# Second product of the experts two tiles late and laid between the first one's matmuls; shared second matrix by output columns

## Chip, cores, metric

One NeuronCore of a Trainium2 chip. The metric is the device time in microseconds (us) of one run of the whole kernel; the median of three runs stands below. The engines are TensorE (PE; its weight loads are shown as PEld), VectorE (DVE), ScalarE (ACT), GpSimd (POOL) and SyncE (SP, which issues the DMAs).

## What is computed

A block of three parts on 256 tokens of width 1024: attention over a memory of 25088 rows, causal attention with 16 heads, and a mixture of 8 experts with a shared expert. The change is in the third part:

```python
buf = jnp.zeros((E, cap, D), x.dtype).at[e, pos_c].set(xt * keep[:, None], mode='drop')
h = gelu(jnp.einsum('ecd,edf->ecf', buf, w1) + b1[:, None, :])
y = jnp.einsum('ecf,efd->ecd', h, w2) + b2[:, None, :]
a = jnp.einsum('ecr,erd->ecd', gelu(jnp.einsum('ecd,edr->ecr', buf, wd)), wu)
out = out + (y + a)[e, pos_c] * keep[:, None] * w[:, None]
...
sh = gelu(xt @ sw1 + sb1) @ sw2 + sb2 + gelu(xt @ swd) @ swu
out = out + 0.2 * sh
```

Here D = 1024, the hidden width is 4096, and an expert takes at most 40 rows for each of a token's two choices, so 80 rows (SLOTS) for both.

## The kernel before

The third part runs as 8 rounds, one for each expert (seven in a loop, the last written out). A round streams 36 pieces of weights of 1 MB, called halves here and numbered 0 to 35: 16 of w1 (`("w1", k, x)`, half x of hidden tile k, with 256 hidden columns and all 1024 rows), 16 of w2 (`("w2", k, x)`, 512 hidden rows and half x of the output columns), and 2 each of the shared matrices sw1 and sw2 (a round does one eighth of the shared expert). The table HALVES sets the order of the halves, for all engines alike. Each engine runs its own function `half(e, n)` for n = 0 to 35, and semaphores with running counts tie them together.

For precision every fp32 weight is split in two fp32r parts. SP loads half n into one of 6 raw buffers (RAW), as soon as DVE has done with half n - 6. ACT copies it to `w_hi` (L524), DVE subtracts to get `w_lo` (L867), both into one of 3 slots (SPLIT) that half n shares with half n - 3. So ACT may write half n when PE has done with half n - 3 (semaphore `w_used`), and DVE follows ACT. The 80 token rows of an expert also have two parts, side by side in `xs_hl` (160 columns).

PE's work on a half:

- w1, the **first product**: 16 "high" matmuls (L1320: weights 128x128 from `w_hi`, 160 columns move) into bank x of PSUM, and 8 "low" matmuls (L1325: weights `xs_hl`, 80 wide, 256 columns of `w_lo` move) into bank 2. The lows come out with the hidden units along the free side, so they have to be turned: ACT copies them to `a_sb` (L558), PE transposes them in four pieces for a whole tile (L1294). DVE adds up: ACT copies the high part (L560), DVE adds the second part (L876) and the turned lows (L880). Then come ACT's GELU (L566, four instructions), its high part (L570) and DVE's low part (L883): `hid_hi` and `hid_lo`.
- w2, the **second product**: 12 matmuls with 512 moving columns (L1332 eight, L1336 four), weights `hid`, into bank 4 + x, which gathers over all tiles of the round.
- sw1 and sw2 (L1347, L1366): 48 matmuls a half for sw1, 48 for the two halves of sw2.

The order of a round before: sw1, w1 of tile 0 (both halves), sw1, w1 of tile 1, then w2 of tile k - 1 after w1 of tile k, and near the end sw2 (two halves) and w2 of the last tile. So the second product is one tile late. The product of a half stands as one block on PE; a turn stands between the two w2 halves that follow. After half 9 and half 12, PE brings the expert before back to the tokens (`combine`, L1277, four matmuls each), and DVE adds these to the result (`add_expert`, L860). The shared product is added by DVE after the round (`add_shared`, L923).

## Time and profile before

| | |
|---|---|
| median of 3 runs | 1204.83 us (1204.27 to 1205.38) |
| profiled execution, its own time | 1204.73 us |
| span of its trace, first to last instruction | 1202.9 us |
| PE busy | 97% of the span |
| DVE busy, ACT busy | 77%, 68% |
| DMA | 331.7 MB, 276 GB/s over the span |

The page cuts the span in 40 slices; the granted clock of PE is at 9 tenths or more in all of them. The 8 rounds fill the span from about 310 us to the end. In the chain of waits (the work that ended last, followed back) PE holds 79% and DVE 11%. A row of the chain is: start us, length us, what; a stretch of it on PE goes from start to start, so matmuls that overlap in the pipeline are counted once. A row of the timeline is: start us, length us, engine, line, operation, tiles, shape and count, in brackets the idle time before it and what ended it; there the length goes to the modelled end, so that neighbours overlap.

### The profile page before, as it was taken

The numbers are of one execution on the slowest core, as the hardware profiler recorded it, in microseconds if no ns is written. First come the engines' busy times: TensorE is split into PE (matmuls) and PEld (weight loads), VectorE is DVE, ScalarE is ACT, GpSimd is POOL, SyncE is SP. The second block draws the span as 40 slices with busy tenths as digits, with TensorE's granted clock in tenths as the row PEclk, the third lists the DMA queues.
The fourth block names the chain that finished last, engine by engine and source line by source line (L and its number), as shares of the span: only waits on it lengthen the run. The fifth ranks groups of instructions, "written<-read, shape, count | busy, mean of one in ns | idle before, by whom it ended". The sixth has DMA issues, their size and how long they took to land.

```text
span 1202.9 us, 19781 instructions
## 1 busy us (share of the span) xinstructions
PE 1167.9 (97%) x7418; PEld 933.7 (78%) x7418; DVE 930.7 (77%) x955; ACT 815.6 (68%) x1009; POOL 2.2 (0%) x8
## 2 busy tenths in 40 slices
PE   4999999998999999999999999999999999999998
PEld 3447577777878888888879888978887897879876
DVE  5113344457799889978997999799889979997997
ACT  1110243335988688959877886889688868977894
POOL 0000000000000000000000000000000000000000
PEclk9999999999999999999999999999999999999999
DMA  7605100063699999999999999899999999999991
GB/s 256 258 1 209 71 1 1 1 210 94 232 359 377 332 306 365 374 311 325 362 371 285 354 372 346 303 355 378 324 310 366 373 300 332 371 361 303 358 369 72
DMA packets 239857, 332.15 MB, mean 276 GB/s; under 512 B 15755, under 2 KB 165598, under 8 KB 239056
## 3 DMA queue, kind: packets, MB, share of 16 engines
q1 hardware_dynamic: 239824, 331.70, 81.4%
q8 instruction: 22, 0.36, 0.1%
q14 instruction: 11, 0.09, 0.0%
HBM read 330.63 MB, written 1.05 MB: 276 GB/s over the span
## 4 chain that ended last, share of the span: by engine, by line
PE 79%; DVE 11%; issue 4%; ACT 4%; DMA 1%; DVEq 0%; SPq 0%; ACTq 0%
PE ps L1332 15%; PE ps L1320 12%; PE ps L1325 8%; PE ps L1336 8%; PE ps L1366 7%; PE ps L1347 7%; DVE w_lo L867 6%; PE ps L1232 4%; PE ps L1123 2%; PE ps L1094 2%; ACT w_hi L524 2%; PE ps L1202 1%; DVE x_sb L860 1%; PE ps L1170 1%; PE ps L1294 1%
## 5 line engine op out<-in xcount | busy, mean ns | idle before, releaser
L867 DVE TENSOR_TENSOR w_lo<-raw,w_hi 128x2048 fp32r<-128x2048 f32 x288 | 655.3, 2287 | 73.3 <-ACT w_hi L524 71.6
L524 ACT ACTIVATE w_hi<-raw 128x2048 fp32r<-128x2048 f32 x288 | 549.5, 1914 | 139.8 <-PE ps L1336 63.9
L1320 PE MATMUL ps<-xs_hl,w_hi 128*128 128x160 f32 x2048 | 322.0, 255 | 0.0
L1320 PEld LDWEIGHTS ps<-xs_hl,w_hi 128*128 128x128 f32 x2048 | 315.9, 188 | 5.2
L1325 PE MATMUL ps<-w_lo,xs_hl 128*80 128x256 f32 x1024 | 289.8, 283 | 2.5 <-DVE w_lo L867 2.5
L1325 PEld LDWEIGHTS ps<-w_lo,xs_hl 128*80 128x80 f32 x1024 | 154.7, 151 | 8.5 <-DVE w_lo L867 5.3
L1332 PE MATMUL ps<-w_hi,hid_hi 128*80 128x512 f32 x512 | 141.0, 397 | 0.0
L1336 PE MATMUL ps<-w_lo,hid_hi 128*80 128x512 f32 x512 | 138.5, 391 | 0.0
L1332 PE MATMUL ps<-w_hi,hid_lo 128*80 128x512 f32 x512 | 138.2, 391 | 0.0
L1336 PEld LDWEIGHTS ps<-w_lo,hid_hi 128*80 128x80 f32 x512 | 75.6, 148 | 41.9
L1332 PEld LDWEIGHTS ps<-w_hi,hid_lo 128*80 128x80 f32 x512 | 75.4, 148 | 42.1 <-DVE hid_lo L883 1.6
L1332 PEld LDWEIGHTS ps<-w_hi,hid_hi 128*80 128x80 f32 x512 | 68.0, 149 | 24.5
L566 ACT ACTIVATE late<-late,b_e 128x80 f32<-128x80 f32 x256 | 70.7, 347 | 8.5 <-DVE late L880 8.5
L558 ACT ACTIVATE late<-ps 80x512 f32<-80x512 f32 x64 | 37.4, 584 | 10.1 <-PE ps L1320 10.1
L792 DVE TENSOR_REDUCE s_max<-ps 128x1 f32<-128x128 f32 x16 | 4.7, 292 | 49.2 <-PE ps L1203 49.2
L1347 PE MATMUL ps<-hT_hi,w_hi 128*128 128x256 f32 x256 | 36.8, 286 | 0.0
L880 DVE TENSOR_TENSOR late<-late,ps 128x320 f32<-128x320 f32 x64 | 30.8, 481 | 7.5 <-PE ps L1294 7.5
L1347 PE MATMUL ps<-hT_hi,w_lo 128*128 128x256 f32 x256 | 36.0, 283 | 0.0
L1347 PE MATMUL ps<-hT_lo,w_hi 128*128 128x256 f32 x256 | 35.9, 283 | 0.0
L1366 PE MATMUL ps<-w_hi,shid_hi 128*128 128x512 f32 x128 | 34.3, 390 | 0.0
L1294 PEld LDWEIGHTS ps<-cst,late 80*128 80x128 f32 x256 | 26.8, 141 | 9.7
L1366 PE MATMUL ps<-w_hi,shid_lo 128*128 128x512 f32 x128 | 34.2, 389 | 0.0
(250 smaller groups left out, 1296.9 us busy)
## 6 DMA issues: line engine op xcount, KB each, us to landing
raw<-in_L_ffn_w_dram SPq DMA_DIRECT2D x256, 1024.0 KB, 6.8
raw<-in_L_ffn_sw_dram SPq DMA_DIRECT2D x32, 1024.0 KB, 7.8
ring<-in_L_attn_Wout_dram SPq DMA_DIRECT2D x4, 2048.0 KB, 15.7
ring<-in_ctx_dram SPq DMA_DIRECT2D x2, 2048.0 KB, 9.3
ring<-in_L_attn_Wkvb_dram SPq DMA_DIRECT2D x1, 4096.0 KB, 24.2
ring<-in_L_attn_Wqb_dram SPq DMA_DIRECT2D x1, 3072.0 KB, 17.4
late<-in_L_ffn_wu_dram SPq DMA_DIRECT2D x24, 128.0 KB
arena<-in_L_attn_Wkva_dram SPq DMA_DIRECT2D x1, 1280.0 KB, 16.3
```

What stands on the lines that cost most here:

```text
L524: nc.scalar.activation(w_s[0][:, n % SPLIT, :], raw[:, n % RAW, :], ACT.Copy).then_inc(w_hi_done, 1)
L558: nc.scalar.activation(a_sb, ps[0:SLOTS, 2, :], ACT.Copy).then_inc(a_copied, 1)
L566: last = nc.scalar.activation(hid[:, j, :], hid[:, j, :], ACT.Gelu, bias=b1_e[:, 4 * k + j:4 * k + j + 1])
L867: nc.vector.tensor_tensor(w_s[1][:, n % SPLIT, :], raw[:, n % RAW, :], w_s[0][:, n % SPLIT, :].bitcast(F32), ALU.subtract).then_inc(w_lo_d ...
L1232: last = mm(ps[:, 2 * t + a, :], attn_s[part][:, g % 2, t * P:(t + 1) * P], wout_s[wpart][:, g % 2, a * HALF:(a + 1) * HALF], start=(g == ...
L1294: last = turn(turned[:, j, :], a_sb[:, j * P:(j + 1) * P], ident[0:SLOTS, 0:SLOTS])
L1320: last = mm(two_parts[:, x, j].rearrange("p h s -> p (h s)"), hi[:, c, j * P:(j + 1) * P], xs_hl[:, c].rearrange("p h s -> p (h s)"), star ...
L1325: mm(ps[0:SLOTS, 2, x * TOK:(x + 1) * TOK], xs_hl[:, i // 2, 0, :], lo[:, i // 2, :], start=(i == 0), stop=(i == 2 * NC - 2))
L1332: mm(ps[0:SLOTS, 4 + x, :], hid_s[part][:, k % 2, j, :], hi[:, j, :], start=(k == 0 and j == 0 and part == 0), stop=False)
L1336: last = mm(ps[0:SLOTS, 4 + x, :], hid_s[0][:, k % 2, j, :], lo[:, j, :], start=False, stop=False)
L1347: last = mm(ps[:, 6 + x, j * TOK:(j + 1) * TOK], w[:, c, j * P:(j + 1) * P], hT_s[act_part][:, c, :], start=(c == 0 and act_part == 0 and ...
L1366: last = mm(ps[:, S_BANKS[r], :], shid_s[part][:, 2 * x + j, (r // 2) * P:(r // 2 + 1) * P], w[:, j, (r % 2) * HALF:(r % 2 + 1) * HALF], s ...
```

## The change

The table of halves has a new order (left number = n): 0 sw1; 1, 2 w1 of tile 0; 3 sw1; 4, 5 w1 of tile 1; then 12 **pairs**, each a w2 half followed by a w1 half: (6,7), (8,9), (10,11), (12,13), then 14 sw2, then (15,16), (17,18), (19,20), (21,22), then 23 sw2, then (24,25), (26,27), (28,29), (30,31); last 32 to 35, the w2 halves of tiles 6 and 7. "Pair 13" below is the pair whose w1 half is 13. The second product is thus two tiles late.

In a pair, PE lays the 12 matmuls of w2 between the first 8 highs of w1, and the other 8 highs alternate with the 8 lows (`pair`). A fourth matmul form takes the place of the transposes: `add_low` multiplies ACT's copy of the lows (`a_r`, now by halves) with an identity and gathers into the bank of the highs, two for a w1 half. DVE then makes one TENSOR_REDUCE of bank x per w1 half (the two parts side by side), in place of ACT's copy and two additions a tile. `w_used` is joined by `w_hi_used`, which lets ACT write the next `w_hi` before PE is through with `w_lo`. The sw2 halves are cut by output columns, each with its own `add_shared` two halves later.

```diff
+HALVES = [("s1", 0, 0), ("w1", 0, 0), ("w1", 0, 1), ("s1", 0, 1), ("w1", 1, 0), ("w1", 1, 1)]
+for p in range(2 * STEPS - 4):
+    if p in (4, 8):
+        HALVES.append(("s2", 0, p // 4 - 1))
+    HALVES += [("w2", p // 2, p % 2), ("w1", p // 2 + 2, p % 2)]
+HALVES += [("w2", k, x) for k in (STEPS - 2, STEPS - 1) for x in range(2)]
...
+COPY_AT = {(k, x): n + 2 for k, x, n in W1_AT}
+SUM_AT = {(k, x): 4 if k == 0 else n + (2 if (k, x) in ((1, 0), (STEPS - 1, 1)) else 3) for k, x, n in W1_AT}
+GELU_AT = {(k, x): 5 if k == 0 else n + (4 - x if k == STEPS - 1 else 5) for k, x, n in W1_AT}
+COMBINE = 7
...
-            return sw2.rearrange("(s x j p) d -> s x p j d", x=2, j=2, p=P)[bass.ds(e, 1), x].rearrange("a p j d -> (a p) j d")
+            return sw2.rearrange("(s j p) (x d) -> s x p j d", x=2, j=4, p=P)[bass.ds(e, 1), x].rearrange("a p j d -> (a p) j d")
```

On ACT, in `half`:

```diff
-                act.wait_ge(w_used, at + 1)
+                act.wait_ge(w_hi_used, at + 1)
+                    act.wait_ge(w_lo_done, at + 1 - SPLIT)
-                if n == 34:
+                if n == 30:
                     act.wait_ge(wub_in, 80 * e + 80)
+                    if n == COPY_AT[k, x]:
+                        act.wait_ge(w_used, NHALF * e + w1_at + 1 + SPLIT)
+                        act.wait_ge(a_turned, 2 * (STEPS * e + k) + x + 1)
+                        nc.scalar.activation(a_r[:, :], ps[0:SLOTS, 2 + x, 0:TOK], ACT.Copy).then_inc(a_copied, 1)
+                    if n == GELU_AT[k, x]:
+                        act.wait_ge(parts_added, 2 * (STEPS * e + k) + x + 3)
+                        for j in range(2 * x, 2 * x + 2):
```

On DVE, in `half`:

```diff
+                dve.wait_ge(w_used, at + 1)
                 dve.wait_ge(w_hi_done, at + 1)
+                    if n == SUM_AT[k, x]:
+                        dve.wait_ge(hid_ready, STEPS * e + k + 1)
+                        dve.wait_ge(a_turned, 2 * (STEPS * e + k) + x + 2)
+                        nc.vector.tensor_reduce(hid_q[:, x], two_parts[:, x].rearrange("p j h s -> p j s h"), X, ALU.add)\
+                            .then_inc(parts_added, 1)
-                if n in (29, 31):
+                if n in (12, 13):
                     dve.wait_ge(shid_hi_done, e + 1)
+                for x in range(2):
+                    if n == AT["s2", 0, x] + 2:
+                        add_shared(e, x)
                 if n == COMBINE + 2:
                     add_expert(e, (0, 1))
-                if n == COMBINE + 5:
+                if n == COMBINE + 4:
                     add_expert(e, (2, 3))
```

On POOL, once ahead of the rounds:

```diff
+            nc.gpsimd.tensor_copy(ident_r[:, :], ident[0:SLOTS, 0:SLOTS]).then_inc(pads_set, 1)
```

On PE, new functions (`high`, `low` and `output` issue one matmul each of the first product's two kinds and of the second product):

```diff
+            def add_low(e, q, x, j):
+                if j == 0:
+                    pe.wait_ge(a_copied, 2 * (STEPS * e + q) + x + 1)
+                last = mm(two_parts[:, x, j, 0, :], a_r[:, j * P:(j + 1) * P], ident_r[:, :], start=False, stop=True,
+                          skip_group_check=True)
+                if j == 1:
+                    last.then_inc(a_turned, 1)
+            def pair(e, n):
+                k2, x = HALVES[n - 1][1:]
+                k = HALVES[n][1]
+                if x == 0:
+                    pe.wait_ge(hid_hi_done, STEPS * e + k2 + 1)
...
+                pe.wait_ge(w_hi_done, NHALF * e + n)
+                for j in range(2):
+                    output(e, n - 1, j, 0, 0)
+                pe.wait_ge(w_hi_done, NHALF * e + n + 1)
+                pe.wait_ge(parts_added, 2 * (STEPS * e + k) + x + 1)
+                for j in range(2):
+                    high(e, n, j)
+                    output(e, n - 1, 2 + j, 0, 0)
+                if x == 0:
+                    pe.wait_ge(hid_ready, STEPS * e + k2 + 2)
                 for j in range(4):
+                    high(e, n, 2 + j)
+                    last = output(e, n - 1, j, 1, 0)
+                last.then_inc(w_hi_used, 1)
+                pe.wait_ge(w_lo_done, NHALF * e + n)
+                for j in range(2):
+                    high(e, n, 6 + j)
+                    output(e, n - 1, j, 0, 1)
+                for j in range(2):
+                    if HALVES[n - 2][0] == "w1":
+                        add_low(e, k - 1 + x, 1 - x, j)
+                    last = output(e, n - 1, 2 + j, 0, 1)
+                last.then_inc(w_used, 1)
+                pe.wait_ge(w_lo_done, NHALF * e + n + 1)
+                for c in range(NC):
+                    last_high = high(e, n, NC + c)
+                    last = low(e, n, c)
+                last_high.then_inc(w_hi_used, 1)
+                last.then_inc(w_used, 1)
...
```

In the last round the weights of the shared adapter are loaded after half 0 in place of half 4, and split in half 10 in place of half 20.

How the order stands on the engines, at three places. First PE, in the loop over the rounds. Before, the second and third products of a w2 half, its turn, the next w2 half and the start of the w1 half that follows (`cst` is the table with the identity, `late` holds `a_sb` there):

```order
L1332 MATMUL ps<-w_hi,hid_lo 80x512 x4
L1336 MATMUL ps<-w_lo,hid_hi 80x512 x4
L1294 MATMUL ps<-cst,late 128x80 x4
L1314 REGISTER_ALU
L1332 MATMUL ps<-w_hi,hid_hi 80x512 x4
L1332 MATMUL ps<-w_hi,hid_lo 80x512 x4
L1336 MATMUL ps<-w_lo,hid_hi 80x512 x4
L1314 REGISTER_ALU
L1317 REGISTER_ALU
L1320 MATMUL ps<-xs_hl,w_hi 128x160
L1325 MATMUL ps<-w_lo,xs_hl 80x256
L1320 MATMUL ps<-xs_hl,w_hi 128x160 x2
```

and now, the last third of the w2 half of a pair with the highs (L1326), the two `add_low` (L1312) and the first lows (L1333):

```order
L1326 MATMUL ps<-xs_hl,w_hi 128x160
L1339 MATMUL ps<-w_lo,hid_hi 80x512
L1312 MATMUL ps<-ident_r,a_r 128x80
L1339 MATMUL ps<-w_lo,hid_hi 80x512
L1312 MATMUL ps<-ident_r,a_r 128x80
L1339 MATMUL ps<-w_lo,hid_hi 80x512
L1326 MATMUL ps<-xs_hl,w_hi 128x160
L1333 MATMUL ps<-w_lo,xs_hl 80x256
L1326 MATMUL ps<-xs_hl,w_hi 128x160
```

No two highs stand next to each other any more. Second DVE, in the early halves of a round, around the second `add_expert` (L860 before, L875 now; `x_sb` is the result). Before:

```order
L860 SCALAR_TENSOR_TENSOR x_sb<-ps,tok_w_e,x_sb 128x512
L858 REGISTER_ALU
L860 SCALAR_TENSOR_TENSOR x_sb<-ps,tok_w_e,x_sb 128x512
L914 REGISTER_ALU
L914 COPY tok_w_e<-tok_w 128x2
L915 ISA
L915 COPY ct_e<-late 80x256
L866 REGISTER_ALU
L867 TENSOR_TENSOR w_lo<-raw,w_hi 128x2048
L876 TENSOR_TENSOR late<-late,ps 128x320
```

and now, in halves 11 and 12:

```order
L875 SCALAR_TENSOR_TENSOR x_sb<-ps,tok_w_e,x_sb 128x512
L873 REGISTER_ALU
L875 SCALAR_TENSOR_TENSOR x_sb<-ps,tok_w_e,x_sb 128x512
L940 REGISTER_ALU
L940 COPY tok_w_e<-tok_w 128x2
L941 ISA
L941 COPY ct_e<-late 80x256
L889 REGISTER_ALU
L891 TENSOR_TENSOR w_lo<-raw,w_hi 128x2048
L905 REGISTER_ALU
L906 TENSOR_REDUCE late<-ps 128x160
L911 TENSOR_TENSOR shid_lo<-late,shid_hi 128x512
```

The reduce of half 9 now stands behind the `add_expert` and behind `w_lo` of half 12, and a low part of the shared hidden units (L911) comes behind it. Third ACT, around a GELU. Before:

```order
L524 ACTIVATE w_hi<-raw 128x2048
L564 REGISTER_ALU
L566 ACTIVATE late<-late,b_e 128x80 x4
L570 ACTIVATE hid_hi<-late 128x320
L523 REGISTER_ALU
L524 ACTIVATE w_hi<-raw 128x2048
L557 REGISTER_ALU
L558 ACTIVATE late<-ps 80x512
L560 ACTIVATE late<-ps 128x320
```

and now, in half 18 (after the first sw2 half) and the start of half 19:

```order
L537 ACTIVATE w_hi<-raw 128x2048
L570 REGISTER_ALU
L571 ISA
L572 ACTIVATE a_r<-ps 80x256
L577 REGISTER_ALU
L579 ACTIVATE late<-late,b_e 128x80 x2
L584 REGISTER_ALU
L585 ACTIVATE hid_hi<-late 128x320
L537 ACTIVATE w_hi<-raw 128x2048
```

The copy of the lows, a GELU and `hid_hi` now all stand ahead of `w_hi` of half 19.

## Rows read from the trace of the kernel before

**Rows 1.** The page, busy time of each engine.

```profile
PE 1167.9 (97%) x7418; PEld 933.7 (78%) x7418; DVE 930.7 (77%) x955; ACT 815.6 (68%) x1009; POOL 2.2 (0%) x8
```

**Rows 2.** The chain of waits, longest pieces: sw2 of two rounds that follow.

```profile
505.72 10.89 PE ps L1366 x48
...
617.61 10.89 PE ps L1366 x48
```

**Rows 3.** The chain, 330 to 395 us: two w2 halves and two w1 halves.

```profile
356.23 1.83 PE ps L1332 x8
...
358.99 0.28 PE ps L1294 x4
...
362.10 0.12 PE ps L1325
362.22 0.18 PE ps L1320 x2
...
366.84 1.83 PE ps L1332 x8
```

**Rows 4.** The timeline of PE: the start of a w1 half.

```profile
439.28 0.24 PE L1320 MATMUL ps<-xs_hl,w_hi 128*128 128x160 f32 x1
439.36 0.28 PE L1325 MATMUL ps<-w_lo,xs_hl 128*80 128x256 f32 x1
439.47 0.35 PE L1320 MATMUL ps<-xs_hl,w_hi 128*128 128x160 f32 x2
439.66 0.28 PE L1325 MATMUL ps<-w_lo,xs_hl 128*80 128x256 f32 x1
```

**Rows 5.** The waits, whole span: in total us, how often, longest.

```profile
PEld ps L1325 <- DVE w_lo L867: 5.3, 12, 1.4
...
PE ps L1325 <- DVE w_lo L867: 2.5, 8, 1.3
```

**Rows 6.** Groups of instructions on DVE: count, busy us, mean ns, idle before.

```profile
L793 DVE TENSOR_REDUCE s_max<-ps 128x1 f32<-128x256 f32 x16 | 6.6, 415 | 0.0
```

**Rows 7.** The timeline of DVE, early halves of a round.

```profile
451.27 4.49 DVE L867 TENSOR_TENSOR w_lo<-raw,w_hi 128x2048 fp32r<-128x2048 f32 x2
455.67 0.48 DVE L883 TENSOR_TENSOR hid_lo<-late,hid_hi 128x320 fp32r<-128x320 f32 x1
456.07 1.40 DVE L860 SCALAR_TENSOR_TENSOR x_sb<-ps,tok_w_e,x_sb 128x512 f32<-128x512 f32 x2
...
458.02 2.28 DVE L867 TENSOR_TENSOR w_lo<-raw,w_hi 128x2048 fp32r<-128x2048 f32 x1
```

**Rows 8.** The timeline of ACT, 436 to 446 us and 505 to 512 us.

```profile
441.30 1.10 ACT L566 ACTIVATE late<-late,b_e 128x80 f32<-128x80 f32 x4
442.43 0.47 ACT L570 ACTIVATE hid_hi<-late 128x320 fp32r<-128x320 f32 x1
442.81 1.90 ACT L524 ACTIVATE w_hi<-raw 128x2048 fp32r<-128x2048 f32 x1
...
445.09 0.42 ACT L560 ACTIVATE late<-ps 128x320 f32<-128x320 f32 x1
445.41 1.91 ACT L524 ACTIVATE w_hi<-raw 128x2048 fp32r<-128x2048 f32 x1
...
508.15 1.06 ACT L550 ACTIVATE wub_st<-late 98x1024 fp32r<-98x1024 f32 x1
```

**Rows 9.** The timeline of all engines, and the chain: how fast a wait ends.

```profile
450.90 0.24 PE L1320 MATMUL ps<-xs_hl,w_hi 128*128 128x160 f32 x1
...
451.10 1.92 ACT L524 ACTIVATE w_hi<-raw 128x2048 fp32r<-128x2048 f32 x1 [1.12 <-PE ps L1336]
...
460.70 2.21 DVE w_lo L867
...
462.96 0.34 PE ps L1325
```

**Rows 10.** Windows: busy us of each engine, granted clock, DMA share, GB/s.

```profile
490.00:500.00 10.00, 10.00 (x75) 8.24 (x74) 10.00 (x7) 9.00 (x11) 0.00 (x0) 1.00 1.04 399
```

More of the change, by code:

```diff
@@ new lines, in low, with output @@
+            def low(e, n, c):
+                kind, k, x = HALVES[n]
+                return mm(ps[0:SLOTS, 2 + x, 0:TOK], xs_hl[:, c, 0, :], half_view(w_s[1][:, n % SPLIT, :], n)[:, c, :],
+                          start=(c == 0), stop=(c == NC - 1))
+            def output(e, n, j, part, weight):
+                kind, k, x = HALVES[n]
+                return mm(ps[0:SLOTS, 4 + x, :], hid_s[part][:, k % 2, j, :],
+                          half_view(w_s[weight][:, n % SPLIT, :], n)[:, j, :],
+                          start=(k == 0 and j == 0 and part == 0 and weight == 0), stop=False)
@@ new lines, in half @@
+                if n in PAIRED:
+                    pair(e, n)
+                elif kind == "w1":
+                    pe.wait_ge(w_hi_done, NHALF * e + n + 1)
+                    pe.wait_ge(parts_added, 2 * (STEPS * e + k) + x + 1)
+                    if k == 0:
+                        pe.wait_ge(combT_ready, x + 1)
+                    for c in range(NC):
+                        high(e, n, 2 * c)
+                        last_high = high(e, n, 2 * c + 1)
+                        if c == 0:
+                            pe.wait_ge(w_lo_done, NHALF * e + n + 1)
+                        last = low(e, n, c)
+                    last_high.then_inc(w_hi_used, 1)
+                    last.then_inc(w_used, 1)
+                elif kind == "w2":
+                    if x == 0:
+                        pe.wait_ge(hid_hi_done, STEPS * e + k + 1)
+                    pe.wait_ge(w_hi_done, NHALF * e + n + 1)
+                    for j in range(4):
+                        output(e, n, j, 0, 0)
+                    if x == 0:
+                        pe.wait_ge(hid_ready, STEPS * e + k + 2)
+                    for j in range(4):
+                        last = output(e, n, j, 1, 0)
+                    last.then_inc(w_hi_used, 1)
+                    if n == AT["w1", STEPS - 1, 1] + 1:
+                        add_lows(e, STEPS - 1, 1)
@@ L1353, in half @@
+                    if last_round:
                         pe.wait_ge(swub_stacked, 2)
                         pe.wait_ge(pads_set, 4)
[L1355 to L1368 removed]
@@ L1369, in half @@
-                last.then_inc(w_used, 1)
-                for q in range(1, STEPS):
-                    if n == FIRST_HALF["w1", q] + 2:
-                        turn_lows(e, q)
+                        for t in range(NT):
+                            last = mm(ps[:, 6 + t, :], gs_st[:, t * P:(t + 1) * P], wub_st[:, x, :], start=True, stop=False)
+                        if x == 1:
+                            last.then_inc(swub_used, 1)
+                    for part in range(2):
+                        for j in range(4):
+                            for t in range(NT):
+                                last = mm(ps[:, 6 + t, :], shid_s[part][:, j, t * P:(t + 1) * P], hi[:, j, :],
+                                          start=(part == 0 and j == 0 and not last_round), stop=False)
@@ new lines, in half @@
+                    last.then_inc(w_hi_used, 1)
+                    add_lows(e, 3 if x == 0 else 5, 1)
+                    pe.wait_ge(w_lo_done, NHALF * e + n + 1)
+                    for j in range(4):
+                        for t in range(NT):
+                            last = mm(ps[:, 6 + t, :], shid_s[0][:, j, t * P:(t + 1) * P], lo[:, j, :], start=False,
+                                      stop=(j == 3))
+                    last.then_inc(w_used, 1)
+                if HALVES[n - 1][0] == "w1" and kind == "w1" and n not in PAIRED:
+                    add_lows(e, k, 0)
```

173 lines of the change are left out of this document (69 added, 104 removed).

## The prediction

> **What bounds the kernel now.** I read the engines' shares first: PE is busy for 97% of the span, no other engine for more than 78% [rows 1]. A busy share alone doesn't bound anything, so I went to the chain of waits and looked for its period. The sw2 block of 10.89 us comes again after 617.61 - 505.72 = 111.89 us [rows 2]; eight such rounds are about 895 us of the 1202.9. Within a round the chain is PE almost without a break. In the stretch where one w1 and one w2 half take turns, two of each need 366.84 - 356.23 = 10.61 us [rows 3], so 5.305 us a couple. What PE waits for in its w1 blocks is little: matmuls waited 2.5 us for `w_lo` in the whole span, weight loads 5.3 us, part of that under running matmuls [rows 5]. Over eight rounds that is 0.3 to 0.7 us a round; I take 0.5. So a round is its list of matmuls, at the pace at which PE can take them, and only a shorter list or a faster pace helps. But DVE is close behind. A `w_lo` occupies it for 4.49 - 2.28 = 2.2 us when another follows at once [rows 7], and a couple has two of them and one and a half additions of 0.40 (456.07 - 455.67): 5.0 of the 5.3 us.
>
> **What the change removes: the pace of the highs.** At the start of a w1 half, one high stands alone between wider matmuls: from its start to that of the low behind it 439.36 - 439.28 = 0.08 us pass. Then two highs follow each other, and they take 439.66 - 439.47 = 0.19 us [rows 4]; the chain has 0.18 to 0.19 for every two, and 0.12 for a low [rows 3]. So the second of two highs costs 0.11 and a lone one 0.075 to 0.08. After the change no high of a pair follows a high: eight stand before a 512-column matmul, eight before a low. I take 0.0925 before and 0.075 after: 16 x 0.0175 = 0.28 us a pair, 12 x 0.28 = **3.4 us a round**. The w1 halves of tiles 0 and 1 keep their order and gain nothing. A pair is then 5.305 - 0.28 = 5.03 us.
>
> The rule that speaks against it: the Trainium skill, "TensorE: Matmul & The Clock Gate", section "Back-to-back issue gap", says that in a stream of weight loads and matmuls a matmul of 128 columns takes about 81 ns, more than its columns alone would. By it a high of 160 columns can't fall below that; the gain would be at most 16 x 0.0115 = 0.18 us a pair, an estimate, and the sum about 1206 in place of 1196. The lone high at 0.08 in the trace allows both, so this is weighed as a rival.
>
> **Edits that cost PE nothing new.** Four transposes a tile (0.28 us [rows 3]) become four identity matmuls of the same 80 columns; I book them even. The bounds are 0 and the 0.12 of a low, so -0.28 to +0.2 us a tile. sw2 has 48 matmuls of 512 columns as before. Its DMA rows are half as long, so like those of w2; loads run six halves ahead, some 18 us, and 36 MB in 111 us is 340 GB/s where the trace reaches 399 in a busy stretch [rows 10]. If that cover were gone, ACT would wait for `raw`. The order of the loads in SP's queue stays; those behind `wub_stacked` come free earlier. The copy on POOL is one small one before the rounds; POOL does 2.2 us of work in all [rows 1].
>
> **What the change adds: waits on DVE and ACT.** In a pair, highs begin after two w2 matmuls, 0.46 us in, and need the bank of the half two pairs ago of the same x reduced. The price of that reduce is in no row. Below: a reduce of 256 elements takes 0.415 [rows 6]; the new one reads 320. Above: it does the work of two additions of 0.48 [rows 7], so 0.96. I take 0.48, nearest to the reduce row at 64 elements more, and 0.40 where DVE goes straight on, as from `hid_lo` to the next. For a release I take 0.2 us from PE's next matmul to ACT (451.10 - 450.90) and 0.1 from DVE to PE (462.96 against 460.70 + 2.21) [rows 9]. Four places then come late in each round:
>
> - Pair 7: the reduce waits for the `add_low` just before it: 0.2 + 0.48 + 0.1 - 0.46 = 0.3 us.
> - Pair 13: DVE falls behind. From the start of that reduce to the reduce that pair 13 needs, its queue holds 4 reduces (3 x 0.40 + 0.48), six `w_lo` (13.2), a `hid_lo` (0.40), two additions of an expert (1.40), and two more with the copies behind them (458.02 - 456.07 = 1.95): 18.6, with the release 18.7. PE needs 0.6 for pair 7's wait, 4.6 for the rest of it, 5.03 for each of pairs 9 and 11, twice 0.92 for `combine` (four of 0.23 [rows 3]) and 0.46: 17.5. So 1.2 us late. Before, the same additions lay in a stretch with more PE work.
> - Pairs 20 and 29: behind an sw2 half the GELU is one half later, ahead of the next `w_hi`. From the end of pair 16: release 0.2, copy of the lows 0.3 (445.41 - 445.09 for 320 columns, now 256), GELU and `hid_hi` 0.25 + 0.38 + 0.38, `w_hi` 1.9 [rows 8], `w_lo` 2.2, reduce 0.48, release 0.1: 6.2 us. PE is there after 5.03 + 0.46 = 5.5. Late by 0.7 each.
> - Pair 31: the adapter's split, moved to half 30, puts 1.06 us [rows 8] and two small copies ahead of `w_hi` of half 31. The 0.7 lost in pair 29 has given ACT nearly that much room; 0.1 is left.
>
> Elsewhere pair, DVE and ACT are within 0.1 of each other: DVE needs 2 x 2.2 + 0.4 + 0.2 = 5.0 us a pair. Sum of the new waits: **3.0 us a round**. Behind a waiting PE stand both products; behind a late reduce on DVE stands the next `w_lo`, which has about 1 us to spare.
>
> **The sum.** 111.9 - 0.5 (old waits, gone or replaced) - 3.4 + 3.0 = 111.0 us a round, 0.9 less; eight rounds 7 us. In the last round the shared adapter's split moves to half 10, into the stretch where DVE is late; it cost some 1 us as well where it was, and I count 1 us of gain at most. The profiled execution took 1204.73 us, 0.1 from the median of 1204.83: 1204.7 - 8.2 = **1196.5 us**. A measurement of this kernel can tell 0.2%, 2.4 us.
>
> **Rivals.**
>
> - *The waits are covered* (20%). The sums for pairs 13, 20 and 29 rest on DVE's order, and each has slack I may have missed. Without the new waits a round is 108.0: 3.9 x 8 = 31 us less, 1173; with half of them 1185. For it: spreading sw2 lets DVE catch up twice. Against it: the queue of 18.6 us is fixed by the order.
> - *The pace of the highs changes by half only* (12%). Then 1.7 us a round, and with PE slower the waits shrink to some 2.4: 112.1, no change, 1203 to 1207. For it: the lone high at 0.08 is one row of two digits. The rule above, of the Trainium skill, ends here.
> - *Slower: the reduce is dear* (13%). Every 0.1 us more on the reduce delays pair 13 by 0.4, pairs 7, 20 and 29 by 0.1 each: 0.7 a round. From 0.62 on the gain is gone; at 0.8 a round is 111.0 + 2.2 = 113.2, 1214; at 0.96 DVE needs 5.5 us a pair and sets the pace, above 1220. For it: no row shows a reduce with many results and a step between the two that it adds. Against it: 160 results of two are the same 320 reads. The Trainium skill, "VectorE: DVE Perf Modes", section "Rules for kernel authors", calls `tensor_reduce` the slowest DVE operation on a hot path; by that rule the gain of one instruction for three would be lost, and this rival holds. The row of 0.415 does not bear it out.
> - *Slower: the highs keep their pace* (3%): only waits come, some 1.5 us after PE's longer pairs, 1212.
>
> **Chances.** My forecast, 1188 to 1202, has 52%. Faster by over 0.2%: forecast and covered waits, 0.72. Within 0.2%: 0.12. Slower: 0.16. The range takes half of the covered case and the reduce up to some 0.75 us: 1182 to 1208.
>
> **What will show it.** Starts in a pair: a high then 0.075 to 0.08 to the next matmul; 0.11 would be wrong. The period of the rounds 111.0. TENSOR_REDUCE with a mean of 480 ns. PE's waits for DVE some 24 us in the span, at pairs 13, 20 and 29; if they are at other places, or ACT waits for `raw`, my reasons are wrong even at the right time.

## The result, and the profile after

The changed kernel takes **1212.62 us** in the median (nine runs, 1211.04 to 1222.55) against 1205.38 for the kernel before on the same chip: ratio 1.008, 95% interval [1.0052, 1.0108]. It is slower by 7 us. The forecast was 1196.5, the range 1182 to 1208.

Seven of the nine runs lie between 1211.0 and 1213.2, two at 1222.3 and 1222.6. The profiled execution is one of those two: 1222.31 us, span 1220.5. Of its extra 10 us, 8 are one stop of PE, shown first, because it came back in the experiments. Another 1.5 were lost in the last round: there PE waits 2.2 us at pair 13, and behind it the granted clock is 0.50 (1.2 of 2.4 GHz) between 1142 and 1145 us; q0 below has the same wait without that fall. From the page of the changed kernel, the shares of the engines, the group of the new reduce, and the packets of PE's instructions (packets, MB, share):

```profile
PE 1159.5 (95%) x7418; PEld 946.8 (78%) x7418; DVE 933.6 (76%) x955; ACT 806.1 (66%) x1009; POOL 2.4 (0%) x9
...
L906 DVE TENSOR_REDUCE late<-ps 128x160 f32<-128x320 f32 x128 | 62.2, 486 | 29.4 <-PE ps L1312 25.5
...
q8 instruction: 31, 0.51, 0.2%
```

PE has fallen from 97% [rows 1] to 95%: with the same 7418 matmuls it now waits. The reduce costs 486 ns; 480 was the forecast. The packets are 31, in place of 22 in the kernel before. The timeline of the changed kernel around the stop:

```profile
646.52 0.30 PEld L1326 LDWEIGHTS ps<-xs_hl,w_hi 128*128 128x128 f32 x2
...
652.92 0.50 PEld L1326 LDWEIGHTS ps<-xs_hl,w_hi 128*128 128x128 f32 x2 [6.03 <-issue]
652.96 0.69 PE L1326 MATMUL ps<-xs_hl,w_hi 128*128 128x160 f32 x2 [5.86 <-issue]
```

"issue" means that PE waited for nothing that this view shows; p1 below shows what held it. The round in which this happens takes 120.9 us, its neighbours 112.85, so a stop costs 8.1: six of waiting, and two because behind the pause the granted clock is 0.50 (1.2 of 2.4 GHz; 653 to 656 us). The other rounds are what the median is made of. Their PE timeline, first the pace, then the places where the reduces and `w_lo` come late:

```profile
470.28 0.23 PE L1326 MATMUL ps<-xs_hl,w_hi 128*128 128x160 f32 x1
470.35 0.39 PE L1339 MATMUL ps<-w_hi,hid_lo 128*80 128x512 f32 x1
470.58 0.23 PE L1326 MATMUL ps<-xs_hl,w_hi 128*128 128x160 f32 x1
...
434.83 0.67 PE L1339 MATMUL ps<-w_hi,hid_hi 128*80 128x512 f32 x2
435.58 0.34 PE L1326 MATMUL ps<-xs_hl,w_hi 128*128 128x160 f32 x1
435.76 0.39 PE L1339 MATMUL ps<-w_hi,hid_hi 128*80 128x512 f32 x1
...
452.22 0.63 PE L1339 MATMUL ps<-w_hi,hid_hi 128*80 128x512 f32 x2
453.87 0.34 PE L1326 MATMUL ps<-xs_hl,w_hi 128*128 128x160 f32 x1 [1.02 <-DVE late L906]
454.05 0.39 PE L1339 MATMUL ps<-w_hi,hid_hi 128*80 128x512 f32 x1
...
474.24 0.63 PE L1339 MATMUL ps<-w_hi,hid_hi 128*80 128x512 f32 x2
475.53 0.34 PE L1326 MATMUL ps<-xs_hl,w_hi 128*128 128x160 f32 x1 [0.67 <-DVE late L906]
...
500.94 0.63 PE L1339 MATMUL ps<-w_hi,hid_hi 128*80 128x512 f32 x2
502.23 0.34 PE L1326 MATMUL ps<-xs_hl,w_hi 128*128 128x160 f32 x1 [0.67 <-DVE late L906]
...
510.28 0.43 PE L1339 MATMUL ps<-w_lo,hid_hi 128*80 128x512 f32 x1
510.87 0.34 PE L1326 MATMUL ps<-xs_hl,w_hi 128*128 128x160 f32 x1 [0.16 <-DVE w_lo L891]
...
566.72 0.34 PE L1326 MATMUL ps<-xs_hl,w_hi 128*128 128x160 f32 x1 [1.03 <-DVE late L906]
```

Read it by starts. A high is followed after 0.07 us (470.28 to 470.35), where [rows 4] had 0.19 for two: the pace came. The same high of pair 13 stands at 453.87 and 566.72, so a round is 112.85 us, against 111.89 [rows 2]. Between two matmuls of 512 columns and the high behind them 0.46 us should pass. It is 1.65 at pair 13 (452.22 to 453.87), 1.29 at pairs 20 and 29, 0.75 at pair 7, and 0.59 in place of 0.23 inside pair 31. So 1.19, 0.83, 0.83, 0.29 and 0.36 us of waiting. Behind each wait the first high takes 0.18 (453.87 to 454.05) in place of 0.07. In the stream a high's weights are loaded ahead of it, under the matmul before: the load for the high at 470.28 starts at 470.05. Behind the wait the load starts with the high at 453.87, and the next one only at 453.98. The waits of the weight loads for that reduce, in us, how often, longest, in the changed kernel; in the kernel before DVE's `w_lo` held them for 5.3 [rows 5]:

```profile
PEld ps L1326 <- DVE late L906: 30.5, 28, 1.5
```

The wait inside pair 31 is for the `w_lo` of half 31, and ACT is not what makes it late: its `w_hi` is ready at 507.23. DVE's timeline:

```profile
507.01 0.23 DVE L924 TENSOR_TENSOR ga_st<-late,ga_st 32x80 fp32r<-32x80 f32 x1
507.27 1.22 DVE L929 TENSOR_TENSOR wub_st<-late,wub_st 33x1024 fp32r<-33x1024 f32 x1
508.52 4.50 DVE L891 TENSOR_TENSOR w_lo<-raw,w_hi 128x2048 fp32r<-128x2048 f32 x2
```

DVE's own part of the adapter's split stands ahead of it.

The ledger of one round, from the starts of all its matmuls, against the forecast:

| step of the forecast | forecast | measured |
|---|---|---|
| highs, faster pace | -3.4 | -3.4 |
| old waits gone | -0.5 | -0.7 |
| new waits at pairs 7, 13, 20, 29, 31 | +3.0 | +4.0 |
| four identity matmuls a tile for four transposes | 0 | +0.5 |
| many differences under 0.1 each | none | +0.6 |
| a round | -0.9 (111.0) | +1.0 (112.85) |

Eight rounds at 0.96 make 7.7 us; the medians differ by 7.2. The last round is no better than the others: from its second sw1 half to the end it takes 110.0 us in q0, which has the changed kernel's order and no stop, against 109.0 before.

### The profile page after: what moved, and what is told of

Read it like the earlier page. It is cut to its first block, busy times and chain, and to the rows that moved or that the text cites. A ratio compares the mean times of both kernels' runs of the same rounds, so it can differ in the third digit from the quotient of the medians.

```text
span 1220.5 us, 20650 instructions
## 1 busy us (share of the span) xinstructions
PE 1159.5 (95%) x7418; PEld 946.8 (78%) x7418; DVE 933.6 (76%) x955; ACT 806.1 (66%) x1009; POOL 2.4 (0%) x9
## 4 chain that ended last, share of the span: by engine, by line
PE 76%; DVE 8%; ACT 8%; issue 7%; DMA 1%; DVEq 0%; SPq 0%; ACTq 0%
PE ps L1339 20%; PE ps L1326 11%; PE ps L1333 7%; PE ps L1440 7%; ACT w_hi L537 5%; PE ps L1462 5%; PE ps L1248 4%; DVE w_lo L891 4%; PE ps L1469 3%; PE ps L1139 2%; PE ps L1110 2%; DVE late L906 2%; PE ps L1218 1%; PE ps L1186 1%; PE ps L1203 1%
## 5 line engine op out<-in xcount | busy, mean ns | idle before, releaser
L1326 PE MATMUL ps<-xs_hl,w_hi 128*128 128x160 f32 x2048 | 419.5, 245 | 28.4 <-DVE late L906 20.4
L1326 PEld LDWEIGHTS ps<-xs_hl,w_hi 128*128 128x128 f32 x2048 | 369.0, 190 | 55.9 <-DVE late L906 30.5
L1333 PE MATMUL ps<-w_lo,xs_hl 128*80 128x256 f32 x1024 | 228.6, 281 | 0.0
L1339 PE MATMUL ps<-w_hi,hid_lo 128*80 128x512 f32 x512 | 161.4, 396 | 0.0
L1339 PE MATMUL ps<-w_lo,hid_hi 128*80 128x512 f32 x512 | 159.1, 406 | 0.0
L1333 PEld LDWEIGHTS ps<-w_lo,xs_hl 128*80 128x80 f32 x1024 | 153.5, 150 | 3.6
L572 ACT ACTIVATE a_r<-ps 80x256 fp32r<-80x256 f32 x128 | 48.8, 381 | 79.0 <-PE ps L1333 64.5
L906 DVE TENSOR_REDUCE late<-ps 128x160 f32<-128x320 f32 x128 | 62.2, 486 | 29.4 <-PE ps L1312 25.5
L1312 PEld LDWEIGHTS ps<-ident_r,a_r 80*128 80x128 f32 x256 | 47.2, 191 | 2.3
L1312 PE MATMUL ps<-ident_r,a_r 80*128 80x80 f32 x256 | 47.6, 216 | 0.0
L1440 PEld LDWEIGHTS ps<-hT_hi,w_hi 128*128 128x128 f32 x256 | 33.2, 190 | 0.9
## 6 DMA issues: line engine op xcount, KB each, us to landing
ring<-in_L_attn_Wqb_dram SPq DMA_DIRECT2D x1, 3072.0 KB, 17.5
```

What stands on the lines that cost most here:

```text
L572: nc.scalar.activation(a_r[:, :], ps[0:SLOTS, 2 + x, 0:TOK], ACT.Copy).then_inc(a_copied, 1)
L906: nc.vector.tensor_reduce(hid_q[:, x], two_parts[:, x].rearrange("p j h s -> p j s h"), X, ALU.add)\
L1312: last = mm(two_parts[:, x, j, 0, :], a_r[:, j * P:(j + 1) * P], ident_r[:, :], start=False, stop=True, skip_group_check=True)
L1326: return mm(two_parts[:, x, j].rearrange("p h s -> p (h s)"), half_view(w_s[0][:, n % SPLIT, :], n)[:, c, j * P:(j + 1) * P], xs_hl[:, c]. ...
L1333: return mm(ps[0:SLOTS, 2 + x, 0:TOK], xs_hl[:, c, 0, :], half_view(w_s[1][:, n % SPLIT, :], n)[:, c, :], start=(c == 0), stop=(c == NC - 1))
L1339: return mm(ps[0:SLOTS, 4 + x, :], hid_s[part][:, k % 2, j, :], half_view(w_s[weight][:, n % SPLIT, :], n)[:, j, :], start=(k == 0 and j = ...
```

## The experiments

All times are medians, all ratios are to the kernel before on the same chip; that of e2 is of its three shortest runs. "Round" is the time between the first `w_hi` of one round and of the next.

| run | us | ratio, interval | round |
|---|---|---|---|
| e2 additions later | 1226.29 | 1.0105 [1.0054, 1.0156] | 112.6 |
| e3 GELU earlier | 1201.49 | 0.9993 [0.9976, 1.001] | 111.2 |
| e4 highs later | 1254.37 | 1.0415 [1.0401, 1.0428] | 119.6 |
| e5 blocks | 1278.11 | 1.061 [1.0596, 1.0624] | 123.0 |
| p1 waits in the loop | 1260.96 | 1.0473 [1.0457, 1.0489] | 120.8 |
| p2 e4, loop moved | 1218.12 | 1.0115 [1.01, 1.0131] | 112.1 |
| p3 e3, split at 32, loop moved | 1214.59 | 1.0086 [1.0073, 1.01] | 111.6 |
| p4 all, loop moved | 1212.88 | 1.0069 [1.0055, 1.0082] | 111.5 |
| q0 shorter loop | 1211.40 | 1.0062 [1.0048, 1.0075] | 112.8 |
| q4 e3, split at 26 | 1194.63 | 0.9921 [0.9907, 0.9934] | 110.5 |
| q1 q4, e2 and e4 | 1190.06 | 0.9882 [0.9866, 0.9897] | 110.1 |
| q2 q1, shid_lo on POOL | 1199.45 | 0.9963 [0.995, 0.9977] | 111.3 |
| q5 q1, DVE reordered | 1180.97 | 0.9804 [0.979, 0.9817] | 108.9 |
| q6 q1 without shid_lo | 1186.60 | 0.9845 [0.9832, 0.9859] | 109.5 |

The theory at the start: every wait of PE has one chain behind it, each can be shortened by itself, and what the change gains in pace then shows. The rival: DVE has too much to do once PE is faster, and a wait that is removed comes back elsewhere.

### Four single edits: e2, e3, e4, e5

```diff
-                if n == COMBINE + 4:
+                if n == COMBINE + 5:
                     add_expert(e, (2, 3))
```

> Of the changed kernel only one line moves: the second pair of additions of an expert's product, with the two copies behind them, stands on DVE one half later (slot 12 in place of 11), so behind the reduce for which pair 13 waits instead of ahead of it. Theory (the reduce is late because of what stands ahead of it in DVE's queue): 1.95 us leave that queue, the wait of 1.19 us at pair 13 with its 0.10 of restart is gone in each round, a round falls from 112.85 to 111.6 us, the time to about 1202. Rival (DVE is short of time in this stretch as a whole, and whatever stands first, something is late): the wait appears at the w_lo or the reduce behind it, or in front of the sw2 half at 14, and the time stays at 1209 to 1213.

A round fell by 0.25 us, not by 1.25. The wait at the first high of pair 13 is gone and another stands 4 us later in the same pair. DVE's timeline in e2, and PE behind it:

```profile
787.72 0.48 DVE L906 TENSOR_REDUCE late<-ps 128x160 f32<-128x320 f32 x1
788.12 0.68 DVE L911 TENSOR_TENSOR shid_lo<-late,shid_hi 128x512 fp32r<-128x512 f32 x1
788.72 1.40 DVE L875 SCALAR_TENSOR_TENSOR x_sb<-ps,tok_w_e,x_sb 128x512 f32<-128x512 f32 x2
790.32 0.17 DVE L940 COPY tok_w_e<-tok_w 128x2 f32 x1 [0.19 <-DVE x_sb L875]
790.47 0.29 DVE L941 CAST ct_e<-late 80x256 fp32r x1
790.67 2.28 DVE L891 TENSOR_TENSOR w_lo<-raw,w_hi 128x2048 fp32r<-128x2048 f32 x1
...
793.01 0.34 PE L1326 MATMUL ps<-xs_hl,w_hi 128*128 128x160 f32 x1 [0.75 <-DVE w_lo L891]
```

The reduce is now early (787.72), but `shid_lo`, the additions and the copies stand between it and the `w_lo` of half 13, which PE needs for its lows. So far the rival fits. The median of 1226 is no measure of this: two of the six runs took 1209.4, the others 1224.9 to 1236.6. That is 15.5 to 27.2 us higher, what two or three stops cost; the trace of e2 is of a run without one, so this is not shown.

```diff
-GELU_AT = {... n + (4 - x if k == STEPS - 1 else 5) ...}
+GELU_AT = {... n + (4 - x if k == STEPS - 1 else 4 if (k, x) in ((3, 1), (5, 1)) else 5) ...}
```

> Of the changed kernel the GELU, hid_hi and hid_lo of the two tiles that stand behind an sw2 half (tiles 3 and 5) come one half earlier: in halves 17 and 26 in place of 18 and 27. Theory (pairs 20 and 29 wait because ACT does GELU and hid_hi ahead of the w_hi of halves 19 and 28, so the w_lo and the reduce behind it are late): the two waits of 0.84 us with 0.10 of restart each are gone, 1.9 us a round, 1212.6 - 15 = about 1198. Rival (hid_lo now stands ahead of the w_lo of half 18, and DVE has no time to spare): a wait for w_lo of some 0.4 us appears in pairs 18 and 27, and half of the gain is left, 1204 to 1208.

The waits of pairs 20 and 29 are gone and none stands in pairs 18 and 27. Half a microsecond came back at pair 31, where the adapter's split on ACT stands ahead of a `w_hi`: 0.88 us of waiting there, for ACT. A round is 111.2, 1.6 less. Seven of twelve runs took 1199.9 to 1201.5, five 1207.8 to 1208.5: the stop again.

```diff
-                for j in range(2):
+                for j in range(4):
                     output(e, n - 1, j, 0, 0)
...
-                for j in range(2):
-                    high(e, n, j)
-                    output(e, n - 1, 2 + j, 0, 0)
```

(e4; the eight highs then alternate with the eight matmuls that follow.)

> Of the changed kernel only PE's order inside a pair moves: the highs begin behind four matmuls of w2 in place of two, and run to the last of them; still no high follows a high. Theory (the waits are for the reduce, at the first high of a pair): each shrinks by the 0.46 us of two more matmuls of 512 columns, pair 7 by 0.25, pair 13 by 0.46, pairs 20 and 29 by 0.46 each, pair 31 by 0.36: 2.0 us a round, 1212.6 - 16 = about 1197. Rival (what is late is not the reduce but the whole of DVE, w_lo too): PE waits the same at w_lo a little later, and the time stays within 4 us of 1212.6.

```diff
-                    high(e, n, 2 + j)
-                    last = output(e, n - 1, j, 1, 0)
+                    last = output(e, n - 1, j, 1, 0)
...
+                    high(e, n, 2 * c)
+                    last_high = high(e, n, 2 * c + 1)
+                    last = low(e, n, c)
```

(e5)

> Of the changed kernel PE's order inside a pair alone is undone: the w2 half as a block of 12, then the w1 half as high, high, low. All else (slots on ACT and DVE, sw2 spread, the reduce) stays. Theory (the change of PE's order brings both the gain and the waits): highs cost 0.0925 again, 3.4 us a round more; but the first high comes 2.3 us later, so that the reduce is never waited for and 4.0 of the 4.9 us of waits go: 112.85 + 3.4 - 4.0 = 112.2 us a round, 1205 to 1209. Rival A (the waits come from the slots and the spread sw2, wherever the highs stand): about 116 us a round, 1238. Rival B (the highs' pace in the changed kernel is no gain of the order): 109 us a round, 1180.

Both missed by 50 to 70 us, and by the same thing: in every round from the second to the seventh PE stops for 5 to 6 us behind the first w1 half, waiting for "issue" as above, and the pages show 76 packets of instructions. 76 is 22 and six times 9. Apart from the stop, e4 did a third of what was expected (p2 shows its round without it): the waits of pairs 20 and 29 fell from 0.83 to 0.31, that of pair 13 to 0.93, and that of pair 31 grew to 0.75. In e5 highs cost 0.11 for every second one again (a pair without a wait takes 5.33 us, in the changed kernel 5.03), yet PE waited still: 1.0 at pair 13, 0.4 at 20 and 29, 1.1 at 31, for `w_lo`. So neither pure case of e5 held: with the highs 2.3 us later most of the lateness on DVE is still there.

### The stop: p1, p2, q0

The loop of the rounds holds 1637 instructions of PE in the compiled program before, 1640 after (e2 and e3 too), 1646 in e4 and 1658 in e5; between two jumps back the traces show 1634, 1638, 1644 and 1656. In the order of these numbers the stop came in no execution, some, and all.

```diff
+                if n == NHALF - 1:
+                    for _ in range(12):
+                        pe.wait_ge(pads_set, 4)
```

> Of the changed kernel nothing moves; PE's loop gets 12 waits on a count that was reached long before, six instructions more (the loop holds 1646 in place of 1640; 1637 in the kernel before). It takes no work away and adds none. Theory (in e4 and e5 PE stopped near 6 us at one place of each round because its loop's instructions were fetched again, and that depends on how many the loop holds): PE stops behind the first w1 half in all six rounds that follow a jump back, the page shows 76 packets of PE's instructions in place of 22, each stop costs some 8 us with the lower clock behind it, 1212 + 49 = about 1260. Rival (the stops in e4 and e5 came from the order of PE's matmuls, which changes what the other engines and the loads do): no stop, 1212 to 1214.

It came as expected, 1260.96 us. The page's row of packets of p1:

```profile
q8 instruction: 76, 1.25, 0.4%
```

The timeline of p1, at the first of its six stops:

```profile
425.94 0.69 PE L1326 MATMUL ps<-xs_hl,w_hi 128*128 128x160 f32 x2 [5.63 <-issue]
```

Its windows (PE, PEld, DVE, ACT, POOL, granted clock, DMA share, GB/s):

```profile
420.00:430.00 10.00, 4.37 (x25) 4.20 (x25) 2.29 (x1) 2.18 (x2) 0.00 (x0) 0.69 1.06 361
```

Six instructions that do nothing cost 49 us. During the stop the loads go on at 361 GB/s. What holds PE is the jump back at the end of its loop (ns shortest, median and longest of the seven executions of the branch), in the kernel before and in p1:

```profile
L1421 PEldq COMPARE_BRANCH  x7: 83/215/233, 418.4 to 1089.7; - x7
...
L1524 PEldq COMPARE_BRANCH  x7: 83/7013/7268, 418.5 to 1143.8; - x7
```

The shortest, 0.08 us, is the last, which leaves the loop. The six that jump take some 0.22 us in the kernel before and 7.0 to 7.3 in p1; in the changed kernel five take 0.22 to 0.24 and one, at 645.2, takes 7.33. With nine packets of instructions for each long jump, it is PE's code that is missing, not data.

```diff
+            for _ in range(392):
+                pe.wait_ge(consts_in, 16)
```

(p2: e4 and this, ahead of the rounds; two waits make one instruction.)

> e4 (highs two matmuls later) with 196 instructions more in PE's program far ahead of the rounds, where PE has nothing to do (392 waits on a count that was reached). The loop itself is that of e4 to the instruction, but stands 196 places later. Theory (what matters is where the loop lies against the 16 KB packets of 256 instructions: its end stands 0.70 into a packet in e4, 0.68 in the changed kernel, 0.67 before, and now 0.47): no stop, 22 to 24 packets, a round of 111.5 us and 1253 - 49 = about 1204. Rival (the size alone decides): the stop in each round stays, 1250 or more.

The packets fell to 23 and no round has a stop, with the loop of e4 unchanged to the instruction: where the loop lies decides, not its length alone. The time is 1218 and not 1204, because the 196 instructions were not free where I put them: the first `w_hi` starts at 280.8 us in place of 269.0. I had taken PE for idle there, from its wait of 9.8 us for DVE. Without that the kernel is at about 1206, and its round of 112.1 (111.5 expected) is what e4 gains without the stop: 0.7 us.

```diff
-                    pe.wait_ge(combT_ready, 4)
...
-                    pe.wait_ge(pads_set, 4)
...
-                pe.wait_ge(y_ready, e + 1)
```

(q0, with `combT_ready` waited for once ahead of the loop.)

> The changed kernel with a few waits of PE taken out of the loop that other waits on the same engine imply (combT_ready waited for once ahead of the rounds, pads_set, and a second wait for y_ready and ct_ready): the loop holds 1636 instructions in place of 1640, and ends five places earlier in its 16 KB packet; the kernel before ends three places earlier still. The order of all work stays. Theory (stops come from where the loop ends in a packet): no stop in any run, 22 to 23 packets, 1211 to 1213 in every run. Rival (the stops of the changed kernel, two of nine runs, have another cause): some runs at 1220 or more.

1211.1 to 1212.2 in all five runs, 22 packets. Five runs could be luck, as seven of nine had no stop before; but the 29 runs of the six q kernels all lie within 2.3 us of the shortest of their kernel. Counted in packets of 256 instructions (the figure of the page of the Trainium skill cited below), the loop's last instruction stands at place 166 before, about 169 in the six q kernels (no stop in any of them), 174 in the changed kernel (some executions), 180 and 192 in e4, p1 and e5 (every round), 120 in p2. The differences between these places are also those of the instructions that the traces show up to the first jump; where a packet begins is taken from the compiled program. The Trainium skill, "Runtime: NRT & Kernel Launch", section "Instruction fetch mechanics", states that PE's instruction memory holds 128 KiB, 2048 instructions, and is refilled in blocks of 16 KiB, 256 instructions; a taken branch to a target outside the current two blocks would force a fetch. The sizes agree with packets of 16 KB in the trace. The last statement does not: the kernel before jumps back over more than six packets in each round, and fetches nothing until the last, with jumps of 0.22 us: its trace has no packet between 402.5 and 1091.8 us. That the block fetched ahead throws out one that the loop needs again is my reading, and an argued one; no run here shows the memory itself.

### The waits one by one: p3, p4, q4, q1

p3 and p4 carry p2's 196 instructions, and their 11 us.

```diff
-                if n == 30:
+                if n == 32:
```

(p3: with e3. Four places, ACT's and DVE's part of the split of `ga` and `wub`.)

> e3 (GELU of tiles 3 and 5 one half earlier) with the split of the adapter's wub and ga at half 32 in place of 30, and the 196 instructions ahead of the rounds. Theory (pair 31 waits because ACT does the adapter's split ahead of the w_hi of half 31): its wait, 0.88 us with 0.10 of restart in e3, is gone, a round of 110.3 us, and no run has a stop: 1201 - 8 = about 1193, all runs within 2 us. Rival (ACT or DVE late whatever stands there: the wait goes to the w2 halves 32 to 35): 1199 to 1202.

The rival held: pair 31 waits no more, but PE waits at half 34 for `hid_hi` and `hid_lo` of the last tile, 0.41 and 0.23 us by the waits, about 1 us a round in all. A round of 111.6 is no better than e3's.

> All together: an expert's second pair of additions one half later (e2), GELU of tiles 3 and 5 one half earlier (e3), highs two matmuls later (e4), the adapter's split at half 32, and the 196 instructions ahead of the rounds. Theory (each wait has its own cause): pairs 20 and 29 1.9 us a round, pair 31 0.5, pair 7 0.25, pair 13 from 1.3 to some 0.6: 112.85 - 3.3 = about 109.5 us a round, 1212 - 27 = 1185. Rival (DVE is short of time as a whole, so PE waits for w_lo instead): 1193 or more, no better than the kernel with GELU and split alone.

111.5 a round, so no better than p3: the rival again, for two reasons, the split at 32 and the `w_lo` of half 13 as in e2.

q4 is q0 with e3 and the split at half 26 (the same four places).

> q0 with GELU of tiles 3 and 5 one half earlier (as e3) and the adapter's split at half 26, behind the second sw2 half, in place of 30. At half 32 it only moved the wait to the w2 halves. Theory (behind an sw2 half ACT has 1.4 us free): the waits of pairs 20, 29 and 31 are gone without a new one, a round of 110.2 us, 1212 - 21 = about 1191. Rival (its part on DVE, 1.45 us, delays the w_lo of half 27 and all behind it, and pair 29 waits again): 1197 to 1201.

110.5 a round, 1194.63, between the two: behind the second sw2 half ACT and DVE do have the room. 0.2 us of waiting is left at pair 29, and pairs 7 and 13 wait as before. q1 adds e4 and e2; PE's wait for `hid_ready` also stands one high later there:

> q4 with the highs two matmuls later in a pair (as e4) and the second pair of an expert's additions one half later (as e2). Theory: the 0.25 us at pair 7 go, and of the 1.3 at pair 13 some 0.5 to 1.1 appear at pair 16: a round of 109.5 to 109.9 us, 1186 to 1189. Rival (highs that stand later need their weights and w_lo no later, so nothing but the place of the wait changes): as q4, 1191.

1190.06 and 110.1 a round, a little above what was expected: one wait is left, PE for the `w_lo` of half 13 in each round. The two timelines of q1:

```profile
448.40 0.48 DVE L906 TENSOR_REDUCE late<-ps 128x160 f32<-128x320 f32 x1
448.80 0.68 DVE L911 TENSOR_TENSOR shid_lo<-late,shid_hi 128x512 fp32r<-128x512 f32 x1
449.40 1.40 DVE L875 SCALAR_TENSOR_TENSOR x_sb<-ps,tok_w_e,x_sb 128x512 f32<-128x512 f32 x2
...
451.35 2.29 DVE L891 TENSOR_TENSOR w_lo<-raw,w_hi 128x2048 fp32r<-128x2048 f32 x1
...
453.69 0.34 PE L1326 MATMUL ps<-xs_hl,w_hi 128*128 128x160 f32 x1 [0.94 <-DVE w_lo L891]
```

### Sum or order: q2, q6, q5

```diff
+            def shared_lo(e):
+                pool.wait_ge(shid_hi_done, e + 1)
+                nc.gpsimd.tensor_tensor(shid_s[1][:, :, :], shid[:, :, :], shid_s[0][:, :, :].bitcast(F32),
+                                        ALU.subtract).then_inc(shid_ready, 1)
```

> q1 with the shared expert's shid_lo taken from DVE (two of 0.60 us in halves 12 and 13) and given to POOL, as one instruction. Theory (in the stretch of pairs 9 to 16 DVE is short of time, so that moving work about only moves the wait, and only less work for DVE takes it away): the wait at pair 13 or 16 is gone, 0.5 to 1.2 us a round, so 4 to 10 us under q1, 1179 to 1184. Rival (the wait comes from the order of the reduce and the w_lo, not from DVE's sum): as q1. If POOL's work slows DVE beside it, w_lo is longer than 2.285 us in that stretch.

It became 9 us slower than q1. The timelines of POOL and DVE in q2:

```profile
771.34 3.94 POOL L1050 TENSOR_TENSOR shid_lo<-late,shid_hi 128x1024 fp32r<-128x1024 f32 x1 [107.37 <-ACT shid_hi L567]
...
773.33 4.09 DVE L891 TENSOR_TENSOR w_lo<-raw,w_hi 128x2048 fp32r<-128x2048 f32 x1
```

POOL ends at 775.28, 1.95 us into a `w_lo` that takes 4.09 in place of 2.28. DVE lost 1.8 us for the 1.2 that it was spared. PE now waits 1.04 us for a reduce at pair 11 as well, and at pair 13 as long as in q1 (1.14). The Trainium skill, "SBUF — State Buffer", section "Who interferes with whom", states that a DVE instruction with two inputs in SBUF contends with a GpSimd instruction that reads SBUF, and that the later one blocks. The trace agrees: the `w_lo` that began before POOL (770.73, 2.29 us) lost nothing. So q2 does not tell sum from order; the next two do.

> q1 without shid_lo: the two subtractions of 0.60 us are left out and shid_lo is set to zero once ahead of the rounds (so the shared expert's product lacks its low part; PE does the same matmuls). Theory of the sum: 1.2 us less for DVE a round, the wait of 1.24 us is gone, 1190 - 9 = 1181. Theory of the order: only the first of the two stands ahead of the w_lo of half 13, so the wait falls by 0.6 us, 1185 to 1186.

```diff
-                if n in (12, 13):
+                if n == COMBINE + 6:
+                    add_expert(e, (2, 3))
+                if n == 13:
...
-                if n == COMBINE + 5:
-                    add_expert(e, (2, 3))
+                if n == COMBINE + 7:
                     dve.wait_ge(pads_set, 4)
```

(q5; PE's wait for `shid_ready` moves from the start of the sw2 half to the matmuls of its low part.)

> q1 with the work that stands ahead of the w_lo of half 13 on DVE put behind it: the second pair of an expert's additions in slot 13 in place of 12, behind them both shid_lo (one was in slot 12), and the copies of the next expert's weights in slot 14; PE waits for shid_lo only ahead of the matmuls that read it. DVE has the same work in a round. Theory of the order (PE waits 1.24 us in pair 13 for the w_lo of half 13 because 2.55 us of other work stand ahead of it that nobody needs yet): the wait is gone and no other takes its place, 110.1 - 1.2 = 108.9 us a round, 1190 - 9 = 1181. Theory of the sum (DVE has too much to do between pairs 9 and 16): the wait comes back at the sw2 half, for the additions, shid_lo or the w_lo of half 14, 1187 to 1191.

q6 takes 1186.6 and leaves 0.51 us of the wait: the order's number, not the sum's. q5 takes 1180.97, does all the work, and the wait is gone. DVE's timeline in q5:

```profile
445.93 0.48 DVE L906 TENSOR_REDUCE late<-ps 128x160 f32<-128x320 f32 x1
446.33 2.28 DVE L891 TENSOR_TENSOR w_lo<-raw,w_hi 128x2048 fp32r<-128x2048 f32 x1
448.53 1.40 DVE L875 SCALAR_TENSOR_TENSOR x_sb<-ps,tok_w_e,x_sb 128x512 f32<-128x512 f32 x2
449.85 1.28 DVE L913 TENSOR_TENSOR shid_lo<-late,shid_hi 128x512 fp32r<-128x512 f32 x2
```

And from its waits:

```profile
PEld ps L1327 <- DVE w_lo L891: 0.8, 1, 0.8
```

The `w_lo` now follows the reduce at once, and the additions and `shid_lo` run while PE does lows. In the span one such wait of 0.8 us is left. q5 is 2.0% faster than the kernel before and 2.6% faster than the changed one, with all its work: besides the order on ACT, DVE and PE only waits have changed that others imply.

## Why the forecast was wrong, by its own steps

- **The pace of the highs held.** 0.07 to 0.08 from a high to whatever follows, 3.4 us a round, as booked, and a pair without a wait takes 5.03 us, the forecast's figure. That they keep their old pace is refuted by the starts. So is, for a high between wider matmuls, the 81 ns of the Trainium skill, "TensorE: Matmul & The Clock Gate", section "Back-to-back issue gap": a high of 160 columns takes 0.07.
- **The waits stood where they were forecast, and were too small.** This is the step that failed: the term of +3.0 us a round measured +4.0, 1.0 of the 1.9 us by which the sum missed. Pair 13: 1.2 forecast, 1.19 measured; DVE's queue (435.04 to 453.87, 18.8 us for 18.7) and PE's way (17.6 for 17.5) were both a tenth longer than the forecast, so that the difference came out by some luck. Pair 7: 0.3 and 0.29. Pairs 20 and 29: 0.7 each and 0.83; in the trace the chain from the end of pair 16 (469.21) to the high (475.53) takes 6.3 us, not 6.2, and from every release a few hundredths were missing. Pair 31: 0.1 and 0.36; the forecast priced the adapter's split on ACT, but the wait came from DVE's part of it, 0.23 and 1.22 us, which had no term. And each wait costs 0.10 us more at its end, five times a round, for the weights that are then loaded in the open; no term stood for that. 3.0 became 4.0.
- **Booked as even, and not even.** In a pair an identity matmul takes 0.04 us to the next matmul, and the 512-column matmul behind it some 0.035 longer: 0.15 for the two of a half, about what half of the transposes cost with the matmul behind them (0.14). But six of the sixteen halves have their two next to each other, at the sw1 and sw2 halves and at two of the w2 halves. There the second takes 0.10 and the matmul behind it 0.04 to 0.09 longer, 0.21 in all. On average that is 0.06 us a tile more than the transposes, 0.5 a round. The bounds that I gave, -0.28 to +0.2 a tile, held it; they were left out of the range.
- **Small losses had no term.** Some 0.6 us a round, each under 0.1, at the sw2 halves, the adapter and single matmuls; their cause is open.
- **The gain of 1 us booked for the last round did not come.** The round is 1.0 us slower, like the others: with the shared adapter's split in half 10, PE waits 2.2 us at pair 13 there by the profile, 1.0 in the other rounds.
- **The net was a small difference of large terms.** -3.9 and +3.0 gave -0.9; an error of a third in the second term turns the sign. The chance of 0.16 for slower rested mostly (0.13) on a dear reduce, and the reduce cost 486 ns. The way it went, waits of the forecast kind a third larger, stood nowhere among the rivals, although its price was at hand.
- **The rival of covered waits was near what is possible.** It gave 108.0 us a round; q5 reaches 108.9. I gave it 20% for this kernel, whose order is fixed. For the idea of the change it was the right number.
- **What was not foreseen at all:** the stop. It lies outside the median here, but decides whether two edits, e4 and e5, look ruinous.

Open: why the jump back finds its code at some places of the loop and not at others, and why the changed kernel stops in some executions only; and the 0.6 us of small losses.

## What to carry to other kernels

When an edit makes the bounding engine faster, list each queue that fed it with the time at which its result is needed, and put work that nobody needs yet behind the next thing that somebody does: here 2.55 us of such work on DVE ahead of one `w_lo` cost 1.2 us a round. Reordering it gave the 1.2 back, 9 us in all; leaving out the 0.6 us of it that stood ahead gave 0.6 a round. Write the price of a wait with its restart, and let a net that is a difference of large terms have a range as wide as their errors. Before judging an edit to a loop of PE, compare the packets of instructions on the page: here nine more a round went with a jump back of 7 us in place of 0.2, because the loop was fetched again.
